# A two-layer graph network: TensorE takes fewer row gathers, GpSimd takes more, and aggregates are fetched by node groups

### What is the reference?

```python
# 3125 nodes, 53125 edges sorted by dst; 128 node features, 64 in the first message
h = relu(layernorm(x))
proj = h @ W_fs + b_fs                                  # (3125, 64)
agg = segment_max(relu(proj[src]), dst)                 # stage one; empty segments give 0
x = x + h @ W_gn + b_gn + (agg @ W_gin + b_gin)
h = relu(layernorm(x))
msg = concat([h[dst], h[src], edge_attr, u[0]], axis=1)
agg = segment_sum(relu(msg @ W1.T + b1), dst)           # stage two
x = x + relu(concat([h, agg, u[0]], axis=1) @ W2.T + b2)
```

### What was edited?

In stage one TensorE makes a pair of blocks in odd steps only; GpSimd gathers all four pairs in even steps, and the extra block in every fourth step is dropped. In stage two TensorE makes none: the split of the table, the one-hots, the products and their copies are gone. The two bias rows of the first layer move into its weight product. The gathers by node go group by group (groups of four tiles of 128 nodes): each waits for as many stored chunks as its last node needs, by a count read from the data, and the middle takes the groups in another order. Empty nodes read a row of zeros, so two passes that masked the aggregates are dropped. The histogram of dst runs a few steps ahead, so that the places of the segments are known before stage one ends.

```diff
+ORDER = [0, 1, 4, 5, 2, 3, 6]
+MID_GROUPS = [GROUPS[q] for q in ORDER]
...
-        def gathers2(k):
-            return (TPC - 1, int(k == 0)) if k % SHARE == 0 else (TPC, 0)
+        def blocks1(k):
+            return TPG if k % 2 else TPC
...
             def gather1(i, k):
                 g = RING * i + k
-                pool.wait_ge(pick1_loaded[k], 16 * i + 16)
+                pool.wait_ge(pick1_loaded[k], 16 * i + 16 if k % 2 else 32 * i + 32)
                 if not isinstance(i, int):
                     pool.wait_ge(rows_t, g - RING + 1)
                 pool.sem_inc(turn, 1)
-                for j in range(TPG):
+                for j in range(blocks1(k)):
                     for half in range(2):
-                        if not isinstance(i, int) and (k, j, half) == (XK, XJ, 1):
-                            continue
                         nc.gpsimd.indirect_dma_start(
...
             pool.wait_ge(rows_known, 1)
-            for k in range(RING):
-                pool.wait_ge(stored1[k], 16 * (NCH1 // RING))
-            for t in range(NT):
+            for q, g in enumerate(MID_GROUPS):
+                needed = pool.value_load(copies1[P - 1:P, ORDER[q]:ORDER[q] + 1], min_val=1, max_val=NCH1 + RING)
+                pool.wait_ge(copied1, needed)
+                pool.sem_inc(turn, 1)
+                for t in g:
...
             def gather2(i, k):
-                each, more = gathers2(k)
-                for j in range(each + more if isinstance(i, int) else each):
+                for j in range(TPC):
                     nc.gpsimd.indirect_dma_start(
...
-            for k in range(RING):
-                pool.wait_ge(stored2[k], 16 * (NCH // RING))
-            for t in range(NT):
+            for q, g in enumerate(GROUPS):
+                needed = pool.value_load(copies2[P - 1:P, q:q + 1], min_val=1, max_val=NCH + RING)
+                pool.wait_ge(copied2, needed)
+                pool.sem_inc(turn, 1)
+                for t in g:
...
             # VectorE, stage one: one-hots of one half a step, for every second step
-            def hots_x(n, k):
...
+                if ahead or k < 2:
+                    hots(2 * i + k // 2 + 1, k % 2)
...
             # TensorE and VectorE, stage two
-                if hot:
-                    pe.wait_ge(row2_split, HOTS * i + k // SHARE)
-                    for part in range(NSPLIT):
-                        last = nc.tensor.matmul(bank[2 + k % 2][:, TPG * P:], row_parts2[:, part, :], ident_bf[:, :],
-                                                start=False, stop=(part == NSPLIT - 1))
...
-            def piece2(i, k):
...
-            def hots2(i, k):
```

More of the change, by code:

```diff
@@ L171, in gnn_program @@
         empty = sb("empty", [P, NT])
-        filled = sb("filled", [P, NT])
+        sum_at_f = sb("sum_at_f", [P, NT])
+        last_chunk = sb("last_chunk", [P, NG], i32)
+        last_chunk_f = sb("last_chunk_f", [P, NG])
+        in_upper = sb("in_upper", [P, 1 + NG])
+        both_halves = sb("both_halves", [P, NG])
+        step1_f = sb("step1_f", [P, NG])
+        copies1 = sb("copies1", [P, NG], i32)
+        copies2 = sb("copies2", [P, NG], i32)
+        last_i = sb("last_i", [P, NT], i32)
         last_f = sb("last_f", [P, NT])
@@ L359, in feed1 @@
                 g = RING * i + k
-                if not isinstance(i, int):
-                    sp.wait_ge(got1[k], 16 * gathers1(k, i))
+                if not (isinstance(i, int) and i == 0):
+                    sp.wait_ge(got1[k], 16 * 2 * blocks1(k) * i)
                 sp.dma_start(pick[:, k, 0:2 * TPG], src1[bass.ds(g, 1), :, :].rearrange("o p c -> (o p) c")
                              ).then_inc(pick1_loaded[k], 16)
+                if k % 2 == 0:
+                    sp.dma_start(pick[:, k, 2 * TPG:], src_hot1[:, bass.ds(2 * g, 2)]).then_inc(pick1_loaded[k], 16)
             def zero1(i, k):
@@ L403, in _ @@
                 zero1(0, k)
-            sp.dma_start(src_i2[:, :], src2.rearrange("(n s) p j -> s j p n", s=SHARE)[0, TPG, :, 1:],
-                         allow_slow_non_contiguous=True).then_inc(src2_loaded, 16)
-            with sp.Fori(1, NCH1 // RING) as i:
+            sp.dma_start(max_rows[HALF:, :], zeros[0:1, 0:2 * FE]).then_inc(blank_stored, 16)
+            sp.dma_start(sum_rows[EPAD:, :], zeros[0:1, 0:F]).then_inc(blank_stored, 16)
+            for k in range(RING):
+                feed1(1, k)
+                zero1(1, k)
+            for table, end, tail in ((max_rows, HALF, RING), (sum_rows, EPAD, RING2)):
+                blank = table[end - tail * CH:end, :].rearrange("(b p r) f -> b p (r f)", p=P,
+                                                                r=2 * TPC * F // table.shape[-1])
+                for b in range(blank.shape[0]):
+                    sp.dma_start(blank[b, :, :], zeros[:, :]).then_inc(blank_stored, 16)
+            with sp.Fori(2, NCH1 // RING) as i:
                 for k in range(RING):
@@ L433, in pick2 @@
                 if not isinstance(i, int):
-                    each, more = gathers2(k)
-                    sp.wait_ge(got2[k], 16 * (each * i + more))
+                    sp.wait_ge(got2[k], 16 * TPC * i)
                 elif k < RING:
-                    sp.wait_ge(got1[k], 16 * gathers1(k, NCH1 // RING))
+                    sp.wait_ge(got1[k], 16 * 2 * blocks1(k) * (NCH1 // RING))
                 sp.dma_start(pick[:, k, 0:TPC], src2[bass.ds(c, 1), :, :].rearrange("o p c -> (o p) c")
@@ L565, in _ @@
                     gather2(i, k)
-            for k in range(RING):
-                pool.wait_ge(stored2[k], 16 * (NCH // RING))
[L570 to L575, removed]
+            pool.wait_ge(seeded, 16 * NT)
+            for q, g in enumerate(GROUPS):
+                needed = pool.value_load(copies2[P - 1:P, q:q + 1], min_val=1, max_val=NCH + RING)
+                pool.wait_ge(copied2, needed)
+                pool.sem_inc(turn, 1)
+                for t in g:
+                    nc.gpsimd.indirect_dma_start(
+                        out=agg2[:, t, 0:F], out_offset=None, in_=sum_rows[:, :],
+                        in_offset=bass.IndirectOffsetOnAxis(ap=last_at[:, t:t + 1], axis=0),
+                    ).then_inc(agg_got[q], 16)
         @block.scalar
@@ L626, in split_row, with finish1 @@
             def split_row(i, k):
[L628 to L632, removed]
+                n = 2 * i + k // 2
+                act.wait_ge(row_made, 2 * n + 2)
+                if not (isinstance(i, int) and n < 2):
+                    act.wait_ge(rows_t, 2 * n - 2)
+                nc.scalar.copy(row_parts[:, k // 2, :, :, :],
                                row_ps.rearrange("p (h s f) -> p s h f", h=2, s=NSPLIT)).then_inc(row_split, 1)
-            split_row(0, 0)
+            def finish1(i, k):
+                if k % 2 == 0:
+                    split_row(i, k)
+                store1(i, k)
             for k in range(RING):
-                split_row((k + 1) // RING, (k + 1) % RING)
-                store1(0, k)
+                finish1(0, k)
             with act.Fori(1, NCH1 // RING - 1) as i:
                 for k in range(RING):
-                    split_row(i + (k + 1) // RING, (k + 1) % RING)
-                    store1(i, k)
+                    finish1(i, k)
+            act.wait_ge(blank_stored, 16 * (2 + RING // 2 + RING2 // 2))
             for k in range(RING):
-                if k + 1 < RING:
-                    split_row(NCH1 // RING - 1, k + 1)
-                store1(NCH1 // RING - 1, k)
+                finish1(NCH1 // RING - 1, k)
+            for k in range(RING):
+                act.wait_ge(stored1[k], 16 * (NCH1 // RING))
+                act.sem_inc(copied1, 1)
             def copy_agg1(q):
-                m = len(GROUPS[q])
+                m = len(MID_GROUPS[q])
                 act.wait_ge(agg1_turned, q + 1)
@@ L659, in _ @@
                 norm_std(q, 1)
-            for q, g in enumerate(GROUPS):
+            for q, g in enumerate(MID_GROUPS):
                 relu_ht(q, 1)
@@ L686, in store2, with finish2 @@
                               ).then_inc(stored2[k4], 16)
-            def split_row2(i, k):
-                n = HOTS * i + k // SHARE
-                act.wait_ge(piece_done, SHARE * (n + 1))
-                if not (isinstance(n, int) and n == 0):
-                    act.wait_ge(summed, SHARE * n + 1)
-                nc.scalar.copy(row_parts2.rearrange("p s f -> p (s f)"), row_ps2).then_inc(row2_split, 1)
-            def finish2(i, k, last=False):
-                if k % SHARE == SHARE - 1 and not (last and k >= RING2 - SHARE):
-                    split_row2(i, k)
+            def finish2(i, k):
                 relu2(i, k)
@@ L717, in _ @@
             for k in range(RING2):
-                finish2(NCH // RING2 - 1, k, last=True)
+                finish2(NCH // RING2 - 1, k)
             store2(NCH // RING2 - 1, RING2 - 1)
+            for k in range(RING):
```

(199 more changed lines are left out.)

336 lines of the change are left out of this document (100 added, 236 removed).

### What does the profiler show before the change?

One profiled execution on the slowest core, in us unless ns is written; L12 is line 12 of the kernel. 1 busy time (PEld: TensorE's weight loads), 2 busy tenths in 40 slices (PEclk: granted clock), 3 DMA queues, 4 the chain that ended last, 5 costly groups with the idle time before them and its releaser, 6 DMA issues.

```text
span 1005.2 us, 21920 instructions
## 1 busy us (share of the span) xinstructions
PE 861.8 (86%) x7356; PEld 702.7 (70%) x7356; DVE 813.0 (81%) x1095; ACT 230.9 (23%) x431; POOL 728.7 (72%) x778
## 2 busy tenths in 40 slices
PE   7479999888888888648179999999999999999965
PEld 6479999887878878537157667777766776766654
DVE  5669999878888887557289999999999999999823
ACT  2211111111111111113222333333323333323311
POOL 5667777777777777577777777777777777777654
PEclk7789999999999999858679999999999999999965
DMA  4784444443434344227657777777787877877523
GB/s 114 173 226 153 132 152 131 146 125 121 150 120 150 121 128 125 60 62 243 229 155 234 233 239 238 232 239 238 226 239 240 237 236 239 241 229 236 171 66 85
DMA packets 131524, 178.76 MB, mean 178 GB/s; under 512 B 54009, under 2 KB 65390, under 8 KB 131366
## 3 DMA queue, kind: packets, MB, share of 16 engines
q1 hardware_dynamic: 85350, 99.59, 30.4%
q0 software_dynamic: 23680, 37.86, 17.7%
q10 hardware_dynamic: 22464, 40.90, 10.9%
HBM read 104.40 MB, written 73.91 MB: 177 GB/s over the span
## 4 chain that ended last, share of the span: by engine, by line
PE 54%; POOL 25%; issue 10%; DVE 4%; DMA 4%; ACT 1%; SPq 1%; POOLq 0%; DVEq 0%; ACTq 0%
POOL rows L515 21%; PE ps L1395 21%; PE ps L1357 9%; PE ps L1377 5%; PE ps L1352 5%; PE ps L1241 4%; PE ps L1361 4%; DMA place<-same_dram 2%; POOL place L572 2%; PE ps L1171 2%; POOL p_out L531 1%; PE ps L1366 1%; PE ps L1319 1%; POOL seed_rows L538 1%; DVE stats L743 1%
## 5 line engine op out<-in xcount | busy, mean ns | idle before, releaser
L556 POOL DMA_INDIRECT rows<-b_tab,pick x365 | 345.9, 948 | 111.3 <-issue 105.5
L515 POOL DMA_INDIRECT rows<-p_tab,pick x300 | 292.5, 975 | 103.8 <-issue 89.3
L1395 PE MATMUL ps<-place,p_out 128*128 128x384 bf16 x1275 | 224.6, 327 | 0.0
L1241 PE MATMUL ps<-same 128*128 128x192 bf16 x2600 | 224.1, 247 | 0.0
L1241 PEld LDWEIGHTS ps<-same 128*128 128x128 bf16 x2600 | 213.3, 98 | 0.2
L812 DVE TENSOR_TENSOR same<-ps,agg_t 128x6400 bf16<-128x6400 f16 x52 | 180.5, 3472 | 1.2 <-PE ps L1207 0.6
L1395 PEld LDWEIGHTS ps<-place,p_out 128*128 128x128 bf16 x1275 | 120.9, 98 | 70.4 <-issue 0.8
L1047 DVE TENSOR_TENSOR_SCAN fill<-same,fill,ps 128x512 f32<-128x512 f32 (+1 forms) x104 | 133.1, 1280 | 37.4 <-PE ps L1352 37.3
L1069 DVE TENSOR_TENSOR_SCAN scan<-same,scan,ps 128x512 f32<-128x512 f32 (+1 forms) x104 | 130.5, 1255 | 0.7 <-ACT ps L676 0.7
L1357 PE MATMUL ps<-edges,w 128*128 128x512 f32 x208 | 107.4, 598 | 0.0
L909 DVE TENSOR_TENSOR_SCAN scan<-place,scan,ps 128x512 f32<-128x512 f32 (+1 forms) x52 | 66.5, 1279 | 50.2 <-PE ps L1258 49.9
(11 more groups left out here) (141 smaller groups left out, 924.4 us busy)
## 6 DMA issues: line engine op xcount, KB each, us to landing
seed_rows<-seeds SPq DMA_DIRECT2D x52, 512.0 KB
edges<-in_edge_t SPq DMA_DIRECT2D x104, 256.0 KB
seeds<-seed_rows SPq DMA_DIRECT2D x104, 256.0 KB
sum_rows<-back ACTq DMA_DIRECT2D x104, 256.0 KB, 2.2
max_rows<-back ACTq DMA_DIRECT2D x52, 256.0 KB, 2.1
rows<-b_tab,pick POOLq DMA_INDIRECT x365
same<-same_dram SPq DMA_DIRECT2D x6, 944.0 KB, 7.9
rows<-p_tab,pick POOLq DMA_INDIRECT x300
```

The lines of the kernel that those rows point to most:

```text
L515: nc.gpsimd.indirect_dma_start(out=rows[:, k, j, half * FE:(half + 1) * FE], out_offset=None, in_=p_tab[:, :], in_offset=bass.IndirectOffs ...
L556: nc.gpsimd.indirect_dma_start(out=rows[:, k, j, :], out_offset=None, in_=b_tab[:, :], in_offset=bass.IndirectOffsetOnAxis(ap=pick[:, k, j ...
L1241: last = nc.tensor.matmul(row_ps[:, half * NSPLIT * FE:(half + 1) * NSPLIT * FE], hot_src[:, k % 2, t, half, :], parts[:, t, :], start=(t ...
L1395: last = nc.tensor.matmul(row_ps2, hot_src2[:, t, :], b_parts[:, t, 0:NSPLIT * F], start=(t == 0), stop=(t == NT - 1))
```

### How long did it take before?

| | |
|---|---|
| time, median of 3 (range) | 1002.19 us (1001.8 to 1002.73) |
| the profiled execution: its time, its span | 1007.19 us, 1005.2 us |
| mean granted TensorE clock | 0.93 |
| busy: TensorE, VectorE, ScalarE, GpSimd | 861.8, 813.0, 230.9, 728.7 us |
| chain that ended last, by engine | PE 54%, POOL 25%, issue 10%, DVE 4%, DMA 4% |
| GpSimd gathers in stage one, in stage two | 300, 365 |
| GpSimd gathers by node: middle, end; seed scatters | 25, 25; 25 |

### Did it help?

Run time went up by 11.1%.

The changed kernel took 1114.7 us (median of 10 runs, 1112.66 to 1118.02), the kernel before 1003.06 us in the same runs: a ratio of 1.1107 (95% interval 1.1085 to 1.113), 111.6 us more. The predicted 1121 us was 6 us too high and the range held it.

What follows compares the result with a forecast made beforehand. GpSimd's gathers were taken to pace both stages: 1002 + 80 + 64 - 9 - 11 - 4 = 1122 us, a little less for the dropped masks, so 1121 us, with a range of 1110 to 1138 us.

Steps and rivals of the forecast that it cites:

- GpSimd's issue of gathers: Both stages: GpSimd hardly waits and sets the pace, 0.94 us busy and 0.30 us of issue per gather.
- a wait of 4 us for source numbers: Beginning of stage one: GpSimd's wait of 4.1 us for the source numbers should close, 4 us less.
- TensorE's freed time: Stage two: the freed 100% of TensorE is worth nothing once GpSimd paces the stage.
- +64 us: Stage two: gathers go from 365 to 416, adding 51 x 1.253 = 64 us.
- +80 us: Stage one: gathers go from 300 to 364, adding 64 x 1.25 = 80 us.
- the strongest way to end not slower: GpSimd, both stages: VectorE's comparisons stretch gathers; 855 operations at 1.11 us would give about 1000 us; faster 0.02, same 0.01.
- the waits of 8.6 us in the middle and 11.3 us at the end: GpSimd at the stages' edges: early-stored groups are gathered at once, so both waits close, 9 and 11 us less.
- the rival: GpSimd's gathers: VectorE's comparisons stretch them, and they shorten without them, about 1000 us; faster 0.02, the same 0.01.
- The danger on the other side: Stage two: an emptier TensorE may lose its clock and become the limit, 20 to 50 us more; no separate chance given.

### Why was the prediction right?

**What paces both stages.** The forecast said that GpSimd's issue of gathers sets the pace, not TensorE, which led the chain of waits before with 54% and was 100% busy in stage two. That held. The main cause of the 111.6 us is 115 more gathers of GpSimd at 1.25 us each (0.94 us of work and 0.30 us up to the next), 144 us; the start, the waits and the slow gathers at the edges gave about 23 us of it back, a wait of 4 us for source numbers in the beginning of stage one closed, and in the two stages fewer gathers were stretched by VectorE, which gave about 7 us. The numbers that show it: the kernel before with nothing changed but 51 extra gathers in stage two, whose rows nobody reads, took 61.7 us more, 1.21 us each; the changed kernel took 60 us less with 48 gathers of stage two left out, and 59 us less with 48 of stage one left out.

**What the freed engines are worth.** The forecast gave nothing for TensorE's freed time. With 365 gathers and TensorE full, a gather of stage two took 1.253 us; with 368 and a TensorE busy 65% of the time, 1.249 us. That is 1.5 us in a stage of 457 us, and five stretched gathers at its beginning, under the operations of VectorE that prepared the table for TensorE's products, account for 1.4 us of it. The products themselves cost nothing that can be seen. The page before could mislead: TensorE waited for nothing between 600 and 900 us, and neither did GpSimd. When two engines are both full, taking work from one gives nothing, and giving it to the other costs all of it.

**The sizes.** Stage two was put at +64 us and came at +63.1 us. Stage one was put at +80 us less 4.1 us for a wait on the source numbers, and came at +71.0 us, 5 us below that. The term that was mis-sized is the stretching of gathers by VectorE. The forecast named it as the strongest way to end not slower and put it at nothing in its sum, because the rows showed a constant 0.94 and 0.30 us. But of the 300 gathers of stage one before, 22 took over 1.0 us and had 9.3 us together beyond 0.945 us each; of the 364 after, 11 did, with 3.4 us. The 5.9 us between them are most of the 6 us by which the forecast was too high.

**The edges.** The forecast had the waits of 8.6 us in the middle and 11.3 us at the end close once the gathers by node go in groups, and both did. With all gathers by node put back behind the last store they returned as 8.5 and 11.6 us, and the kernel took 1134.4 us. One thing was missed: at the middle GpSimd now comes to its seed scatters too early and waits 2.94 us for their data, whose chain starts only when the carried row of the middle has been loaded. In the changed kernel's timeline of VectorE and of the queue that loads the row:

```profile
496.32 0.34 SPq L387 DMA_DIRECT2D carry<-max_rows  x1
501.26 0.89 DVE L937 SCALAR_TENSOR_TENSOR p_out<-carry,is_mid,p_out 128x64 f32<-128x64 f32 x4 [9.28 <-DMA carry<-max_rows]
```

The 25 gathers by node of the middle, which had held three slow ones before (1109 ns in the mean, 948 ns after), gave 4 us back there, so the piece ended 1.4 us shorter. Neither was in the forecast; that the wait of 2.6 us and the gain of 4 us nearly cancel is luck.

**The way to end not slower.** That would have needed all 855 gathers and scatters stretched by VectorE's comparisons, which the change cuts, and 1.11 us each without them. The long comparison does not stretch them: in the kernel before, a gather under it took what it takes elsewhere. The 107 gathers that lay wholly within one took 946 ns in the mean.

```profile
253.63 3.49 DVE L812 TENSOR_TENSOR same<-ps,agg_t 128x6400 bf16<-128x6400 f16 x1
253.78 0.94 POOL L515 DMA_INDIRECT rows<-p_tab,pick  x1 [0.30 <-issue]
255.02 0.94 POOL L515 DMA_INDIRECT rows<-p_tab,pick  x1 [0.30 <-issue]
```

Other instructions of VectorE do stretch them. Here are a one-hot of the histogram of dst in stage one, and the addition of the bias rows in the middle, both in the kernel before:

```profile
219.71 0.68 DVE L898 TENSOR_TENSOR hot_lo<-dst_lo,iota_bf 128x1024 bf16<-128x1024 bf16 x1
219.75 1.46 POOL L515 DMA_INDIRECT rows<-p_tab,pick  x1 [0.30 <-issue]
...
430.36 3.49 DVE L978 TENSOR_TENSOR xs<-xs,bias_g 128x3200 f32<-128x3200 f32 x1
431.44 3.23 POOL L531 DMA_INDIRECT p_out<-max_rows,max_at  x1 [0.30 <-issue]
```

Both gathers end 0.82 us after the instruction above them ends. So do, within 0.01 us and these two included, 32 of the 34 gathers and scatters over 1.0 us in this trace, each behind an instruction of VectorE that reads nothing from PSUM; of the other 706, 11 end so. The long comparison reads one operand from PSUM. In stage one 18 of the 22 long gathers stand behind one-hots of the histogram. Both kernels make 52 pairs of these, and in the changed kernel they stretched only 7 gathers; why fewer is open. All stretches together are 15.5 us before and 4.2 us after, so the rival was real in its mechanism and small in its size: 11 us, 6 in stage one, 1 in stage two and 4 in the middle, where the change drops the addition of the bias rows and breaks up the product with the carried row. No run moved these instructions alone; the cause is read from the matching ends.

The Trainium skill, page "SBUF — State Buffer", section "SBUF: two separate sides", says that VectorE and GpSimd share a pair of ports to SBUF as an exclusive lock: a VectorE instruction in a mode that takes the second port, or one with two inputs in SBUF against a GpSimd operation that reads SBUF, holds it to its end if it started first, and the other waits. The trace agrees: the gathers, which read their row numbers from the tile `pick` in SBUF, are stretched under the one-hot with both operands in SBUF (1.46 us) and not under the comparison with one in PSUM (0.94 us).

**The danger on the other side.** The forecast left room for 20 to 50 us more if TensorE lost its clock, an amount that no row of the trace before gave. It did lose part of it: the granted clock in stage two was 1.00 before, with the engine at 100%, and 0.81 after, a mix of the levels 2.4 and 1.2 GHz, with the engine at 64% and waiting for rows in between. A transpose of 128 fetched rows took 275 ns in the mean of stage two before and 326 ns after, with single ones up to 477 ns. This cost nothing: the kernel before with the extra gathers had a clock of 1.00 between 800 and 900 us and needed 520.9 us for its 416 gathers, the changed one 520.3 us. An engine that became slower and still waits for its data is not slow enough to matter.

### What carries over to other kernels?

Price an engine by its pitch, not by its busy share: GpSimd was the limit at "75% busy" because every gather is followed by 0.30 us that the profile calls issue, and the sign is a constant idle time, the same before each instruction. When work is balanced between an engine that makes rows and one that fetches them, count the operations of each per step, multiply by the pitch, and move work only toward the one that waits. The waits at the edges of a stage are a separate account: here gathering by groups was worth 17 to 21 us, while the two stages grew by 71 and 63 us with the new split of the blocks. The groups with the old split were not tried; by these numbers that is the kernel to try next. Before a constant pitch is taken for the whole, look at the longest instructions of the group: they show who holds the engine up.

### What did the runs show of the hardware that was not expected?

- An indirect gather of 128 rows took 0.94 us and 0.30 us to the next one whether its rows had 64 or 128 floats (means of 955 and 946 ns over 364 and 416 gathers, the stretched ones in stage one included), and whether TensorE was busy 64% or 100% of the time. A scatter of 128 rows took 0.98 us and the same 0.30 us.
- A long gather ended 0.82 us after an instruction of VectorE with all its operands in SBUF, which ran as it began or started just then: up to 3.23 us in place of 0.94. Not every gather was caught. In the kernel before, of 40 gathers and scatters over whose first 0.1 to 0.2 us VectorE ran a TENSOR_TENSOR with its operands in SBUF, 28 took over 1.0 us; where one operand was in PSUM it was 1 of 287, and that was the first gather of the kernel.
- The long gathers (over 1.0 us) lay almost all in stage one: 22 of 300 before and 11 of 364 after, and in stage two 5 of 365 and none of 416. The five were under VectorE's preparation of the table for TensorE's products, which the change drops.
- The start varies by some 5 us between executions: the first gather began at 25.34, 25.47, 26.26, 29.45, 30.24 and 30.36 us in six profiles, so differences between two spans of less than that are better read piece by piece.
